# Four-layer decoder: two groups run one after the other in a loop, against two streams a stage apart in straight code

### Which function is being tuned?

```python
ln = lambda x: (x - mean(x)) / sqrt(var(x) + 1e-5)
# layer 0
x = ln(x + ttt_attention(x))                    # triangular solve per sequence, 128 x 128
x = ln(x + cross_attention(x, ctx, mask))       # 16 heads of 8, 77 context tokens
x = ln(x + moe(x, experts=8, hidden=512, gelu)) # 2 experts per token, all 8 computed
# layer 1
x = ln(x + gated_linear_attention(x))           # 4 heads, chunks of 64
x = ln(x + cross_attention(x, ctx, temperature = mlp(statistics of the scores)))
x = ln(x + moe(x, experts=8, two relu layers of 128))
# layer 2
x = ln(x + causal_attention(rope(x)))           # 16 heads of 8, 128 keys
x = ln(x + double_softmax_cross_attention(ctx, x))
x = ln(x + switch_head_attention(x, experts=5, heads=8 of 64))
# layer 3
qkv = batch_norm(x @ W)                         # mean and variance over all 8 sequences
x = ln(x + causal_attention(qkv) @ W_proj)      # one head of 128
x = ln(x + cross_attention(x, ctx))
x = ln(x + fp6_quantised(x) @ fp6_quantised(w).T + bias)
```

### What does the change do?

Each group becomes a stream with buffers of its own and four PSUM banks of its own. Every stage is cut into steps, and a stage's steps are dealt into five equal blocks (`BLOCKS`). Stream 0 is in stage n while stream 1 is in stage n - 1. All engines run the same list of steps: stream 0's first fifth, stream 1's first fifth, stream 0's second fifth, and so on. In the last three stages the streams alternate step by step, three steps apart. No loop, no drain and no clearing of semaphores is left; l3q's result stays in the stream's own buffer.

Inside the stages the following also changes. Norms handle four sequences at once. The scores of l0x, l2a, l2x and l3x have one pair of banks in place of two, and the turned probabilities one bank, filled in halves. In four of the five attentions the sums of the softmax come from TensorE matmuls against a constant (`pick`) into the bank of the values, and ScalarE takes their reciprocal by Ln and Exp; the VectorE reductions, reciprocals and copies and the turning of the sums go. The filler matmuls (`fill`) go. The gelu table is loaded once per expert in l0f, with the exp table loaded back each time.

```diff
+BLOCKS = 5
+        def merged(*parts):
+            steps = [(int(BLOCKS * (n + 0.5) / count), k, stage, n) for k, stage, count in parts for n in range(count)]
+            return [s[1:] for s in sorted(steps, key=lambda s: (s[0], s[1], s[3]))]
+        halves = [stream(k, act_link, dve_link) for k in range(STREAMS)]
+        for n in range(len(STAGES) + 1):
+            parts = [(k, STAGES[n - k], steps[STAGES[n - k]]) for k in range(STREAMS) if 0 <= n - k < len(STAGES)]
+            order += merged(*parts)
+        last = ["l3a", "l3x", "l3f"]
+        lag = 3
+        line = [(stage, n) for stage in last for n in range(steps[stage])]
+        order_last = [(k, *line[t - lag * k]) for t in range(len(line) + lag) for k in range(STREAMS)
+                      if 0 <= t - lag * k < len(line)]
-            with pe.Fori(0, GROUPS) as i:
-                l0a_pe(pe)
-                for s in pe_stages:
-                    s(pe)
-                l3a_first_pe(pe)
-                turn_around(pe, i, 0)
...
+            for k, stage, n in order + order_last:
+                halves[k]["pe"][stage](pe, n)
...
+            def bank(b, n=512):
+                return PS[:, 4 * k + b, 0:n]
...
-            link(nc.vector.tensor_tensor(Y[:, g], y, res[:, g], ALU.add))
-            link(nc.vector.bn_stats(stats[:, g], Y[:, g]))
-            nc.vector.bn_aggr(mv[:, g], stats[:, g]).then_inc(sem("norm_var"), 1)
+                dve_link(nc.vector.tensor_tensor(Y[:], g4(y), res, ALU.add))
+                for g in range(GROUP):
+                    dve_link(nc.vector.bn_stats(stats[:, g], src[:, g]), wait=g == GROUP - 1)
+                for g in range(GROUP):
+                    m = nc.vector.bn_aggr(mv[:, g], stats[:, g])
+                m.then_inc(sem("norm_var"), 1)
...
+                    if sums:
+                        for col in range(4):
+                            h = 4 * s + col
+                            t = nc.tensor.matmul(bank(3)[32 * col:32 * col + 32, 128:256],
+                                                 c("pick", 32 * (2 * half + s), 32)[0:K],
+                                                 PT[0:K, m % 2, h * 128:(h + 1) * 128], start=False, stop=last,
+                                                 skip_group_check=True)
...
+            def attend_pe(pe, h, a, K, low=None, full=None, scored=False):
+                u = h // 2
+                if 1 <= u <= UNITS and h < HALVES - 1:
+                    if h % 2 == 0:
+                        pe.wait_ge(*at("exps", a * UNITS + u))
+                    turn_half(pe, a * UNITS + u - 1, h % 2, K, unit_E(u - 1, K))
+                if h % 2 == 0 and u < UNITS and not scored:
+                    scores(pe, a, u, K, low, full)
+                if values_of(h) is not None:
+                    values(pe, a, values_of(h), K)
...
+            def attend_dve(dve, h, a, done, unit):
+                if h % 4 == 0 and 8 <= h:
+                    normalise(dve, a, done, (h - 8) // 4)
+                if h % 2 == 0 and h // 2 < UNITS:
+                    unit(h // 2)
```

More of the change, by code:

```diff
@@ L111, in constants, with signal_places, take @@
     return c
+STREAMS = GROUPS
+STAGE_SIGNALS = [
[33 rows of a table added]
+]
+LAST_SIGNALS = [
[3 rows of a table added]
+]
+STAGES = ["l0a", "l0x", "l0f", "l1a", "l1x", "l1f", "l2a", "l2x", "l2f", "l3q"]
+def signal_places():
+    slots, places = {}, {}
+    def take(engine, stage, counts):
+        free = [s for s in slots.setdefault(engine, []) if s["stage"] <= stage - 2]
+        for name, total in counts.items():
+            if free:
+                s = free.pop(0)
+            else:
+                s = {"sem": name, "count": 0}
+                slots[engine].append(s)
+            s["stage"] = stage
+            yield name, total, s
+    for stage, engine, counts in STAGE_SIGNALS:
+        for name, total, s in take(engine, STAGES.index(stage), counts):
+            places[name] = [(s["sem"], s["count"] + k * total) for k in range(STREAMS)]
+            s["count"] += STREAMS * total
+    for k in range(STREAMS):
+        for engine, counts in LAST_SIGNALS:
+            for name, total, s in take(engine, 100, counts):
+                places.setdefault(name, [None] * STREAMS)[k] = (s["sem"], s["count"])
+                s["count"] += total
+    return places
 def decoder(nc, x_in, ctx_in, mask_in, w128_in, w64_in, w16_in, w8_in, row_in, con_in, out):
@@ L262, in fill @@
[L262 to L277, removed]
@@ L297, in norms_pe @@
[L297 to L313, removed]
@@ L315, in spread_keys @@
[L315 to L337, removed]
-                    one, bias = low(g)
-                    m = nc.tensor.matmul(bank_, one[rows], bias[rows], start=False, stop=True)
-            for bank_ in banks:
-                if full is not None:
-                    m = nc.tensor.matmul(bank_, *full, start=False, stop=True)
-            m.then_inc(sem("scores"), 1)
@@ L375, in v_spread @@
-        def v_spread(rows):
-            return VS[rows].rearrange("p g (s x) -> p g s x", s=4)[:, :, :, 0:128].rearrange(
-                "p g s (c e) -> p g s c e", c=4)[:, :, :, :, 0:DH]
-        o_ps = PS[:, 6, 0:128]
-        rec_ps = PS[:, 6, 128:256]
-        def values(pe, m, u, K):
-            pe.wait_ge(sem("probs_kept"), m + 1)
-            g, half = u // 2, u % 2
-            for s in range(2):
-                for col in range(4):
-                    h = 4 * s + col
-                    t = nc.tensor.matmul(PS[32 * col:32 * col + 32, 6, 0:128],
-                                         VS[0:K, g, 32 * (half * HALF + h):32 * (half * HALF + h) + 32],
-                                         PT[0:K, m % 2, h * 128:(h + 1) * 128],
-                                         start=half == 0 and s == 0, stop=half == 1 and s == 1)
-            t.then_inc(sem("values_done"), 1)
@@ new lines, in ranks @@
+        def ranks(link, logits, M, n, tie, rank, t1, t2):
+            other, own = bc(logits, 2, n), bc(logits, 3, n)
+            link(nc.vector.tensor_tensor(t1, other, own, ALU.is_gt))
+            link(nc.vector.tensor_tensor(t2, other, own, ALU.is_equal))
+            link(nc.vector.tensor_tensor(t2, t2, bc(tie.rearrange("p (e f) -> p e f", e=n), 1, M), ALU.mult))
+            link(nc.vector.tensor_tensor(t1, t1, t2, ALU.add))
+            link(nc.vector.tensor_reduce(rank, t1, AX.X, ALU.add))
@@ new lines, in stream, with l3q_pe, l3q_act @@
+            qkv = [SP[:, GT * j:GT * j + GT] for j in range(3)]
+            L3Q_STEPS = 1
+            def l3q_pe(pe, i):
+                pe.wait_ge(*at("xT_ready", 10))
+                pe.wait_ge(once("l3_weights"), 6)
+                for j in range(3):
+                    nc.tensor.matmul(bank(j), l3_wT[:, 128 * j:128 * j + 128], XT[:, :],
+                                     start=True, stop=True).then_inc(sem("l3_qkv"), 1)
+            def l3q_act(act, i):
+                for j in range(3):
+                    act.wait_ge(*at("l3_qkv", j + 1))
+                    nc.scalar.activation(qkv[j], bank(j), ACT.Copy).then_inc(sem("l3_qkv_kept"), 1)
@@ new lines, in l3q_dve @@
+            def l3q_dve(dve, i):
+                for j in range(3):
+                    dve.wait_ge(*at("l3_qkv_kept", j + 1))
+                    nc.vector.bn_stats(ch_stats[:, j, 6 * k:6 * k + 6], qkv[j]).then_inc(once("channel_stats"), 1)
+            causal_att, causal_on = g4(E[:, 0:512]), g4(E[:, 512:1024])
+            p_sum = small[:, 0:GROUP]
+            p_turned, vmat = PT[:, 0, 0:512], PT[:, 1, 0:512]
+            flat_ONT = ONT[:].rearrange("p g d -> p (g d)")
+            L3A_STEPS = 8
@@ new lines, in four, with l3a_pe @@
+            def four(pe, b, first, second, turn=False):
+                for g in range(GROUP):
+                    t = slice(g * 128, (g + 1) * 128)
+                    if turn:
+                        m = nc.tensor.transpose(bank(b)[:, t], first[:, t], ident)
+                    else:
+                        m = nc.tensor.matmul(bank(b)[:, t], first[:, t], second(t), start=True, stop=True)
+                return m
+            def l3a_pe(pe, i):
+                if i == 0:
+                    pe.wait_ge(*at("l3a_normed", 3))
+                    four(pe, 3, qkv[2], None, turn=True).then_inc(sem("l3a_v"), 1)
+                if i == 1:
+                    for g in range(GROUP):
+                        t = slice(g * 128, (g + 1) * 128)
+                        nc.tensor.matmul(bank(0)[:, t], qkv[0][:, t], qkv[1][:, t], start=True, stop=False)
+                        m = nc.tensor.matmul(bank(0)[:, t], ident_bf[:, :], causal_bf[:, 0], start=False, stop=True)
+                    m.then_inc(sem("l3a_scores"), 1)
+                if i == 3:
+                    pe.wait_ge(*at("l3a_exp", 1))
+                    four(pe, 1, E[:, 0:512], None, turn=True).then_inc(sem("l3a_pT"), 1)
+                if i == 4:
+                    pe.wait_ge(*at("l3a_v_kept", 1))
```

(200 more changed lines are left out.)

2958 lines of the change are left out of this document (1450 added, 1508 removed), and 36 rows, old and new, of tables (LAST_SIGNALS, STAGE_SIGNALS).

### What did one profiled run look like?

One profiled execution on the slowest core, in us unless ns is written; L12 is line 12 of the kernel. 1 busy time (PEld: TensorE's weight loads), 2 busy tenths in 40 slices (PEclk: granted clock), 3 DMA queues, 4 the chain that ended last, 5 costly groups with the idle time before them and its releaser, 6 DMA issues.

```text
span 1204.0 us, 13919 instructions
## 1 busy us (share of the span) xinstructions
PE 813.1 (68%) x4815; PEld 539.7 (45%) x4829; DVE 741.7 (62%) x1585; ACT 506.2 (42%) x1236; POOL 198.6 (16%) x186
## 2 busy tenths in 40 slices
PE   2879976379774675658889753797756756574472
PEld 1745754145342444527557541453424455243352
DVE  2573144854778869735731448647778698456476
ACT  2453432454245745324444324542457453233342
POOL 2100010000103427321000110001024273010010
PEclk9997985588886566569889865888755665575595
DMA  9000000000000000000000000000000000000000
GB/s 365 35 1 1 1 1 1 1 1 1 1 1 0 1 1 1 1 2 2 1 1 1 1 1 1 1 0 1 1 0 1 1 1 1 0 1 1 0 0 17
DMA packets 1782, 13.41 MB, mean 11 GB/s; under 512 B 216, under 2 KB 368, under 8 KB 1200
## 3 DMA queue, kind: packets, MB, share of 16 engines
q1 hardware_dynamic: 1712, 12.52, 2.7%
HBM read 12.00 MB, written 0.52 MB: 10 GB/s over the span
## 4 chain that ended last, share of the span: by engine, by line
PE 42%; DVE 37%; ACT 10%; issue 8%; POOL 1%; DMA 1%; SPq 0%; DVEq 0%; POOLq 0%; ACTq 0%
PE PS L833 5%; PE PS L842 5%; DVE mx L350 5%; PE PS L363 3%; DVE E L351 3%; DVE VB L1675 3%; ACT PT L372 3%; PE PS L391 2%; PE PS L273 2%; PE PS L334 2%; PE PS L1207 1%; DVE X L259 1%; DVE stats L247 1%; PE PS L1214 1%; DVE sums L401 1%
## 5 line engine op out<-in xcount | busy, mean ns | idle before, releaser
L363 PE MATMUL PS<-con,E 128*77 128x128 f32 (+1 forms) x672 | 114.0, 325 | 38.1 <-POOL E L1484 35.8
L363 PEld LDWEIGHTS PS<-con,E 128*77 128x77 f32 (+1 forms) x672 | 95.1, 177 | 55.6 <-POOL E L1484 41.8
L372 ACT ACTIVATE PT<-PS 77x1024 f32<-77x1024 f32 (+1 forms) x88 | 88.9, 1013 | 46.7 <-PE PS L363 46.2
L789 DVE SCALAR_TENSOR_TENSOR Y<-PS,small,Y 128x128 f32<-128x128 f32 x128 | 36.0, 344 | 102.4 <-PE PS L842 81.9
L334 PE MATMUL PS<-VB,QT 32*128 32x308 f32 (+1 forms) x320 | 76.4, 597 | 29.2 <-DVE big L351 16.0
L317 POOL TENSOR_TENSOR VB<-KT,con 128x308 f32<-128x308 f32 (+1 forms) x40 | 30.1, 768 | 399.0 <-DVE KT L1315 200.3
L391 PE MATMUL PS<-PT,VS 77*32 77x128 f32 (+1 forms) x1280 | 62.9, 324 | 48.4 <-ACT PT L372 48.1
L350 DVE TENSOR_REDUCE mx<-PS 128x8 f32<-128x616 f32 (+1 forms) x80 | 70.2, 878 | 26.0 <-PE PS L334 12.2
L564 ACT ACTIVATE E<-E 128x616 f32<-128x616 f32 (+1 forms) x48 | 39.9, 830 | 80.9 <-DVE E L351 80.9
L391 PEld LDWEIGHTS PS<-PT,VS 77*32 77x32 f32 (+1 forms) x1280 | 36.7, 125 | 80.4 <-ACT PT L372 45.3
L273 PE MATMUL PS<-con,X 128*128 128x128 f32 x72 | 30.3, 421 | 58.6 <-DVE X L259 54.0
(11 more groups left out here) (376 smaller groups left out, 1826.6 us busy)
## 6 DMA issues: line engine op xcount, KB each, us to landing
w<-w_in SPq DMA_DIRECT2D x2, 2048.0 KB, 15.1
w<-w_in SPq DMA_DIRECT2D x1, 2325.5 KB, 22.4
w<-w_in SPq DMA_DIRECT2D x1, 2003.5 KB, 26.6
con<-con_in SPq DMA_DIRECT2D x1, 952.5 KB, 5.3
row<-row_in SPq DMA_DIRECT2D x1, 777.0 KB, 7.3
x_all<-x_in SPq DMA_DIRECT2D x1, 512.0 KB, 3.3
out<-x_all SPq DMA_DIRECT2D x1, 512.0 KB, 2.6
w<-w_in SPq DMA_DIRECT2D x1, 406.0 KB, 5.9
```

The lines of the kernel that those rows point to most:

```text
L363: t = nc.tensor.transpose(PS[0:K, turned_bank(m, two) + h // 4, (h % 4) * 128:(h % 4) * 128 + 128], src[:, h * K:(h + 1) * K], ident)
L372: nc.scalar.activation(PT[0:K, m % 2, :].rearrange("p (b k) -> p b k", b=2), PS[0:K, b:b + 2, :], ACT.Copy).then_inc(sem("probs_kept"), 1)
```

### How fast was the old version?

| | |
|---|---|
| median of 3 runs | 1207.76 us (1204.62 to 1210.51) |
| profiled execution | 1205.8 us, span 1204.0 us |
| mean granted TensorE clock | 0.74 |
| TensorE busy | 813.1 us (68%) |
| VectorE busy | 741.7 us (62%) |
| ScalarE busy | 506.2 us (42%) |
| GpSimd busy | 198.6 us (16%) |

### What happened to the run time?

Change in run time: +8.1%.

The changed kernel takes 1307.07 us (1306.22 to 1307.36, 4 runs) against 1209.13 us before (1204.62 to 1210.77): a ratio of 1.0815, 95% interval 1.0783 to 1.0847. It is 8% slower. The profiled execution took 1307.3 us, its span is 1305.5 us.

A forecast was written before the change was run, and what follows sets the result against it. The prediction held that no engine bounds the kernel, since engines wait for one another in turn. Paired stages at 870 us, the second loop at 130 and start and unpaired stages at 40 made 1040 us, between 950 and 1150.

The forecast's parts named there:

- TensorE's busy share to 85%: Nine first stages, taken twice: about 495 us each at some 72% TensorE busy; 85% would make them 870 us.
- The sum: Whole kernel: 870 us for paired stages, 130 for the second loop, 40 for start and unpaired stages, making 1040 us.
- 25 us of work given back: TensorE: removing the filler matmuls was estimated to give back 25 us, against 50 us for 1024 more matmuls.
- TensorE's load: Whole kernel: TensorE would have about 835 us to do, against 813 busy before.
- The counter-case: Overlap only at edges of fifths, l0x's unit about 4.5 us against 3.1, gains eaten: about 1235 us; chance 0.10 for slower.
- 130 forecast: Second loop, the last stages: 190 us become about 130, since both engines are little over half busy.
- The ends of the loops' turns: Ends of the loops' turns, 13 us where looked at, would vanish; already counted in the sum.
- the 57 us of sums: VectorE would lose the 57 us of softmax sums, leaving it about 685 us of work.

### Why was the prediction wrong?

**The outcome.** The forecast was 1040 us, and the kernel takes 1307 against 1209 before. The main cause is that the streams alternate by fifths of a stage, on top of stage code that is slower by itself. With the same instructions dealt into 25 blocks a stage in place of 5, the kernel takes 1088 us, 219 us less and 10% below the kernel before; with 2 blocks it takes 1329. Each engine works through one common list, so a wait inside stream 0's fifth can be filled only by what stands next in the list, and that is more of stream 0 until the fifth ends. In the trace probabilities ready at 96.84 us are turned at 106.58, after stream 1's whole fifth, and within stream 0's own fifth VectorE waits 2.97 us between its units. Held against the same stages run with one stream alone, the eight pairs of stages overlap by 69 us with fifths and by 291 us with 25 blocks.

The Trainium skill says the same of TensorE, in "TensorE: Matmul & The Clock Gate", section "Step-by-step: what each phase is for": only weight loads are pulled ahead, and "The MATMULs themselves stay in program order". The trace agrees with it: no turning passes the solver's matmuls in those 9.7 us.

**The step that failed: that two streams raise TensorE's busy share to 85% in the paired stages.** In the eight pairs TensorE was busy for 707 of 1029 us, 69%. That is no more than in the same stages of the kernel before, where the trace gives 687 of 988 us, 70% (the prediction put it at 72%). I asked which work was there to fill the waits, and not where it stands in each engine's list. With 25 blocks it is 611 of 807 us, 76%, still short of 85%. That kernel's 1088 us lie within the range I gave, by its shorter busy time and not by the share I assumed.

**The stage code is slower, and I left that out of the sum.** The sum took the work and the stages as they were. One group alone takes 744 us in the changed code, against 605 for half of the kernel before. Five attentions (l0x, l1x, l2a, l2x, l3x) take 398 us there in place of 265, 133 us more, of a difference of 140 in all. Scores and turned probabilities have a single buffer, and the next scores are issued behind a turning that waits for exp. Twice that (139.7 us unrounded) is 279; less the 181 us that two streams save against two lone groups (1488 less 1307), that is the measured 98 us. With 25 blocks they save 400, and the kernel is faster than before.

Issuing the scores ahead of the turning gave back 54 us with two streams (1253 us), and only 12.6 with one (732 us), where two of the three stages that it touches run at half clock and did not gain at all. So the order counts for a part. The low clock is another: in the lone l0x TensorE had a granted clock of 0.53 and a unit of eight heads took 5.8 us, where it took 4.6 at full clock and 3.1 before. The change also took out the fillers, 88 matmuls that the kernel before issued in four attentions (l0x, l1x, l2a, l3x). I priced them at 25 us of work given back and didn't ask what they did for the clock. No run put them back, or the second pair of score banks, so how the rest divides between fillers, single buffers and sums stays open.

**TensorE's load.** I reckoned with 835 us and it is 875 by fifths, though with 25 blocks it is 780 for the same 5715 instructions. A busy time isn't an amount of work: it goes with the granted clock, 0.70 and 0.78 in the mean. TensorE was busy for 95 us less in the order that was 219 us faster. How much of the 219 hangs on the clock alone wasn't tried.

**The counter-case was the right story.** I named it with its mechanism: an engine can't leave a fifth while it waits in it, and a unit of l0x lengthens from 3.1 to 4.5 us (the trace shows 4.6 at full clock). I gave it 1235 us and one chance in ten. The price was 72 us too low. It lengthened one stage, where five attentions lengthened by 133 us a group, and it let the gain of the last stages be eaten, which came in full (137 us for 190).

**What held.** The last three stages, where streams alternate step by step, went from 190 to 137 us (130 forecast): step by step, the two streams did fill each other's waits. The ends of the loops' turns went. l0a alone kept its 39 us. VectorE lost more than the 57 us of sums, 109: the reciprocals and copies that went had 15 us, and norms were batched.

### What carries over to other kernels?

When two streams share in-order engines, make the grain of their alternation about one step: what an engine waits inside a block, no other stream can fill. Here a fifth of a stage took 1307 us and single steps 1088. Before pairing streams, time one stream of the new code alone; here it cost 140 us a group, and only 279 us of overlap would have paid that back. Judge the overlap by pairs of stages against the sum of the two stages before, and not by busy shares over the whole span.

### What did the runs show of the hardware?

TensorE was granted half its clock over stretches in which it was mostly busy. In l0x of one stream alone it was busy for 52.1 of 65 us at a granted clock of 0.53; in l0x of the kernel before it was busy for 27.8 of 37 us at 0.93. The same four transposes of the probabilities took 1.14 us in the lone l0x (68.96 us) and 0.60 us in the changed kernel at full clock (106.58 us). So a high busy share in the profile may itself come from the low clock.

The Trainium skill gives a rule for it in "TensorE: Matmul & The Clock Gate", section "What's actually happening": the clock is throttled by default and activity releases it. The traces agree in one place and not plainly in another. With 25 blocks the pair l0x with l0a had 0.86 at a busy share of 77%, where fifths had 0.69 at 72%; but the lone l0x had 0.53 at 80%. One difference in that stage is that the kernel before had fillers at its start, and a clock of 1.00 from there to 80 us. No run shows whether they are the reason, and with 25 blocks the clock is high without them.

The number of matmuls said little about their cost here. With sixteen fp32 matmuls of 32 weight columns for the sums a unit took 1.08 us from the first of the values to the end of the sums, and with two of 128 weight columns in their place it took 1.07.
